# An attention and feed-forward kernel: another order of loads, maxima, normalisation and fillers in its opening

**Profile.** How to read it: one execution, slowest core, us unless ns; L and a number is a source line. 1 busy time by engine, 2 the same in 40 slices (tenths; PEclk the granted TensorE clock), 3 DMA queues, 4 the chain that set the end, 5 groups by cost and what they waited for, 6 DMA issues and landing times.

```text
span 610.5 us, 11040 instructions; the slowest of 8 cores (607.5 to 610.8 us)
## 1 busy us (share of the span) xinstructions
PE 524.2 (86%) x3586; PEld 399.5 (65%) x3586; DVE 417.5 (68%) x1216; ACT 404.5 (66%) x792; POOL 264.1 (43%) x465
## 2 busy tenths in 40 slices
PE   0797989899899999999899899999997979686756
PEld 0366868567787777878777678777785868352225
DVE  2958643587679678777778877957656873637963
ACT  1393455567757857866876774784687746689780
POOL 2000235339646736726744864673682221106100
PEclk9997989899999999999999999999998979969998
DMA  8202001000200200200110010010253000000000
GB/s 223 93 2 104 2 28 78 2 2 0 105 1 2 105 1 2 103 1 2 63 43 1 0 37 1 2 37 1 78 173 139 1 1 1 2 1 0 1 0 17
DMA packets 5752, 22.16 MB, mean 36 GB/s; under 512 B 1216, under 2 KB 2368, under 8 KB 4288
## 3 DMA queue, kind: packets, MB, share of 16 engines
q1 hardware_dynamic: 5168, 20.88, 10.1%
q10 hardware_dynamic: 528, 0.59, 0.5%
HBM read 21.21 MB, written 0.26 MB: 35 GB/s over the span
## 4 chain that ended last, share of the span: by engine, by line
issue 26%; PE 23%; ACT 18%; DVE 11%; POOL 7%; POOLq 6%; DVEq 5%; ACTq 3%; DMA 1%; SPq 0%
PE pS L864 9%; PE pM L864 7%; ACT pT_cross L701 4%; POOL kx L465 4%; ACT xp L641 4%; PE pO L864 4%; DVEq L1372 3%; ACTq L644 2%; DVE bnst_k L1358 2%; ACT stage L607 2%; POOLq L476 2%; POOLq L474 2%; ACT nat L579 2%; DVE w16m L1347 1%; DMA ident<-ident_in 1%
## 5 line engine op out<-in xcount | busy, mean ns | idle before, releaser
L864 PE MATMUL pO<-pT_cross,v 128*128 128x256 f32 (+3 forms) x442 | 93.8, 363 | 0.0
L455 POOL TENSOR_SCALAR nat<-nat,minus_n,rstd_n 128x128 f32<-128x128 f32 x184 | 85.8, 482 | 4.4 <-issue 4.4
L864 PEld LDWEIGHTS pO<-pT_cross,v 128*128 128x128 f32 (+1 forms) x442 | 76.7, 192 | 8.0
L579 ACT ACTIVATE nat<-pM,gsp 128x256 f32<-128x256 f32 x82 | 36.2, 462 | 66.3 <-PE pM L864 64.4
L864 PE MATMUL pS<-kx,qk 128*128 128x512 f16 (+1 forms) x384 | 71.4, 336 | 7.2 <-POOL kx L465 4.8
L968 PE MATMUL pT<-ident,xp 128*128 128x128 f32 (+1 forms) x480 | 66.6, 279 | 2.3 <-ACT pT_cross L579 1.8
L864 PEld LDWEIGHTS pS<-kx,qk 128*128 128x128 f16 x384 | 35.0, 99 | 45.0 <-POOL kx L465 6.7
L641 ACT ACTIVATE xp<-pS,nmx,expscale 128x1601 f32<-128x1601 f32 x32 | 54.0, 1687 | 13.6 <-DVE nmx L1269 13.4
L1371 DVE TENSOR_REDUCE mx<-pS 128x1 f32<-128x1601 f32 x32 | 58.1, 1815 | 6.7 <-PE pS L864 6.6
L968 PEld LDWEIGHTS pT<-ident,xp 128*128 128x128 f32 (+1 forms) x480 | 56.3, 144 | 4.7 <-issue 2.7
L864 PE MATMUL pM<-w16m,ctx_space 128*128 128x256 f16 (+1 forms) x456 | 57.8, 276 | 1.0 <-ACT stage L607 0.6
(11 more groups left out here) (296 smaller groups left out, 1157.1 us busy)
## 6 DMA issues: line engine op xcount, KB each, us to landing
wraw<-wg SPq DMA_DIRECT2D x8, 1024.0 KB, 4.8
wraw<-wp SPq DMA_DIRECT2D x8, 512.0 KB, 5.7
nat<-factors SPq DMA_DIRECT2D x1, 2048.0 KB, 9.5
nat<-ctx_t SPq DMA_DIRECT2D x2, 800.5 KB, 11.3
w16m<-wsyn SPq DMA_DIRECT2D x1, 1024.0 KB, 4.8
w16m<-wout SPq DMA_DIRECT2D x1, 1024.0 KB, 7.4
stage<-w_small ACTq DMA_DIRECT2D x1, 512.0 KB, 6.8
wraw<-w_small SPq DMA_DIRECT2D x2, 256.0 KB, 8.7
```

Source lines behind the costliest of these rows:

```text
L455: i = pool.tensor_scalar(rows_[:, r, :], rows_[:, r, :], minus_n[:, r:r + 1], rstd_n[:, r:r + 1], ALU.add, ALU.mult)
L579: return act.activation(o, i, ACT.Copy, scale=scale)
L864: i = pe.matmul(o, a, b, start=first and n == 0, stop=last and n == len(pairs) - 1, skip_group_check=lax)
```

**Starting point.**

| | before |
|---|---|
| time, median of 3 runs (lowest to highest) | 619.34 us (615.72 to 656.73) |
| span of the profiled execution, slowest of 8 cores | 610.8 us (607.5 to 610.8) |
| span shown on the page | 610.5 us |
| median of die 0, of die 1 | 608.9 us, 610.2 us |
| busy share of PE, DVE, ACT, POOL | 86%, 68%, 66%, 43% |
| 0 to 11 us: PE, DVE, ACT busy | 0, 0, 0 us |
| 11 to 22 us: PE, DVE, ACT busy | 2.16, 7.67, 3.73 us |
| 22 to 29 us | 7.00, 6.39, 3.89 us |
| 29 to 40 us | 10.97, 6.26, 7.79 us |

**Task.**

```python
x = x + xattn(layernorm(x), ctx)          # 16 heads of 128: self- and cross-attention, fp8 rounding
#   inside: ln_out = ln(layernorm(x)) * ln_w + ln_b     <- a second normalisation of the tokens
#           xq = fp8(ln_out / in_scale), for the four input scales q, qx, k, v
#           q, k, v, qx = xq @ weights;  kx, vx = ctx @ w_kv_x
x = x + ffn(layernorm(x), factors)
x = x + linear_attention(layernorm(x), ctx)  # 16 heads of 16
#   inside: k = ctx @ Wk.T + bk;  v = ctx @ Wv.T + bv
#           k' = relu(k @ Wkf.T) * mask;  kv = sum over rows of k' v
x = x + sparse_ffn(layernorm(x))          # ternary weights, top 10% of 1024
```

**Modification.** The two context halves are loaded first, on the SyncE queue. The tokens, the identity and the columns of parameters move to the ScalarE queue, behind the small weights; the small block-diagonal weights (`bd_sb`, eight loads) move from the ScalarE queue to the SyncE queue, behind the first package of weights. The tokens have a semaphore of their own. VectorE takes the maximum of the first half, the tokens' first statistics, the maximum of the second half, then the first normalisation; the second one's statistics and scaling stand behind the first and the second piece of the context's low part. TensorE transposes the tokens behind the second of the four chunks. The fillers are one, one and three matmuls on the identity and the tokens in place of six on `bd_sb`. ScalarE's four scaled copies of the tokens come after chunks 1 and 3 and, for two, in the second tile of the features.

```diff
-            for dst, src in [(xres[:, 0, :, :], x...), (colv[:], cols), (ident[:], ident_in)]:   # SyncE queue
-                sp_.dma_start(dst, src).then_inc(early_in, 16)
             for k in range(KC):
                 sp_.dma_start(full_ctx[:, k * T:k * T + T], ctx_t[:, k * T:k * T + T]).then_inc(ctx_in[k], 16)
             load_package(0)
             ...
+            sp_.wait_ge(pool_ok, 1)
+            for h in range(8):
+                sp_.dma_start(bd_sb[LD * h:LD * h + LD, :, LF * h:LF * h + LF], wf).then_inc(bd_in, 16)
             for p in range(1, PACKAGES):
                 load_package(p)
@@ GpSimd
-            pool.wait_ge(early_in, 16 * NEARLY)
-            x_rsqrt()
             x_rsqrt()
             pool.wait_ge(ltop_ready, 1)
             pool.tensor_tensor(lroot[:], ltop[:], root_col[:], ALU.pow).then_inc(lroot_ready, 1)
+            x_rsqrt()
@@ ScalarE
+            def token_block(c):
+                for k in range(KC):
+                    b = 6 * k + IN_BLOCK[c]
+                    i = copy(xs[:, c, k * S:k * S + S], xT[:, k, :], inv_in[:, b:b + 1])
+                i.then_inc(xs_ready, 1)
             act.dma_start(stage[:].rearrange("p a n -> p (a n)"), w_small[:, 1:3]...).then_inc(small_in, 16)
+            act.dma_start(xres[:, 0, :, :], x.rearrange("(s p) h -> p s h", p=P)).then_inc(x_in, 16)
+            for dst, src in [(ident[:], ident_in), (colv[:], cols)]:
+                act.dma_start(dst, src).then_inc(early_in, 16)
             act.wait_ge(pool_ok, 1)
-            for h in range(8):
-                act.dma_start(bd_sb[LD * h:LD * h + LD, :, LF * h:LF * h + LF], wf).then_inc(bd_in, 16)
             ...
-            act.wait_ge(t_full[0], seen.next(t_full[0]))
-            for k in range(KC):
-                i = act.activation(xT[:, k, :], pT[0][:, k * S:k * S + S], ACT.Identity, ...)
             act.wait_ge(ctx_scaled, 1)
             ...
             for c in range(4):              # the keys' four chunks
                 ...
-                for k in range(KC):
-                    b = 6 * k + IN_BLOCK[c]
-                    i = copy(xs[:, c, k * S:k * S + S], xT[:, k, :], inv_in[:, b:b + 1])
-                i.then_inc(xs_ready, 1)
+                if c == 1:
+                    ...                     # xT from pT[0], as above
+                if c in (1, 3):
+                    token_block(c // 2)
             for t in range(TT + 2):
                 ...
                     if t == 1:
                         i.then_inc(w_hi, 1)
+                        token_block(2)
+                        token_block(3)
@@ TensorE
+            def warm_up(n):
+                for _ in range(n):
+                    pe.matmul(pS[:, 3, :], ident[:], flat(xres[:, 0, :, :]), start=True, stop=True)
+            pe.wait_ge(x_in, 16)
             pe.wait_ge(early_in, 16 * NEARLY)
             pe.wait_ge(pool_ok, 1)
+            warm_up(1)
             pe.wait_ge(lsquares_ready, 1)
             pe.matmul(pM[:, 0:2], ones[:], lsquares[:], start=True, stop=True).then_inc(lsquares_full, 1)
-            pe.wait_ge(xn_ready, seen.next(xn_ready))
-            turn_x(xn)
+            warm_up(1)
             pe.wait_ge(ctx_top_ready, 1)
             pe.matmul(pO[:, 0:1], ones[:], wmax[:, 0, 0:1], start=True, stop=True).then_inc(ctx_top_full, 1)
-            pe.wait_ge(bd_in, 16 * 8)
-            stay_busy(WARM)
+            warm_up(3)
             pe.wait_ge(small_ready, 1)
             for c in range(4):
                 ...
+                if c == 1:
+                    pe.wait_ge(xn_ready, seen.next(xn_ready))
+                    turn_x(xn)
+            pe.wait_ge(bd_in, 16 * 8)
@@ VectorE
-            dve.wait_ge(early_in, 16 * NEARLY)
             dve.wait_ge(pool_ok, 1)
-            layernorm(xres[:, 0, :, :], xn)
-            statistics_x(xn)
-            dve.wait_ge(lsquares_full, 1)
-            ts(ltop[:], pM[:, 0:2], TINY, ALU.max).then_inc(ltop_ready, 1)
-            apply_x(xn, xn)
-            dve.sem_inc(xn_ready, 1)
             context_maxima(0)
+            dve.wait_ge(x_in, 16)
+            statistics_x(xres[:, 0, :, :])
             context_maxima(1)
             dve.drain()
             dve.tensor_reduce(wmax[:, 0, 0:1], wmax[:, 0, 6:8], AX.X, ALU.max)
             dve.drain().then_inc(ctx_top_ready, 1)
-            ...                             # linv from lroot: now behind ctx_scaled
+            dve.wait_ge(early_in, 16 * NEARLY)
+            dve.wait_ge(lsquares_full, 1)
+            ts(ltop[:], pM[:, 0:2], TINY, ALU.max).then_inc(ltop_ready, 1)
+            apply_x(xres[:, 0, :, :], xn)
             dve.wait_ge(ctx_top_full, 1)
             ...                             # ctx_top, cinv
             dve.drain().then_inc(ctx_scaled, 1)
             ...
             for n, (lo, hi) in enumerate(CTX_PIECES):
                 ...
                 if n == 0:
                     ...
+                    statistics_x(xn)
+                if n == 1:
+                    apply_x(xn, xn)
+                    dve.sem_inc(xn_ready, 1)
```

More of the change, by code:

```diff
@@ L255, in build @@
         pS_all = pS[:, :, :].rearrange("p a b -> p (a b)")
-        early_in, small_in, late_in = sem("early_in"), sem("small_in"), sem("late_in")
+        early_in, small_in, late_in, x_in = sem("early_in"), sem("small_in"), sem("late_in"), sem("x_in")
         ctx_in = [sem(f"ctx_in{k}") for k in range(KC)]
@@ L261, in build @@
         raw_in = [sem(f"raw{j}_in") for j in range(2)]
-        NEARLY, NLATE = 3, 7
+        NEARLY, NLATE = 2, 7
         pool_ok = sem("pool_ok")
@@ L403, in load_package @@
                     sp_.dma_start(wraw[p % 2][:, WMAIN:], wp[p - 2]).then_inc(raw_in[p % 2], 16)
-            for dst, src in [(xres[:, 0, :, :], x.rearrange("(s p) h -> p s h", p=P)), (colv[:], cols), (ident[:], ident_in)]:
-                sp_.dma_start(dst, src).then_inc(early_in, 16)
             for k in range(KC):
@@ L719, in _ @@
             act.wait_ge(early_in, 16 * NEARLY)
-            act.wait_ge(t_full[0], seen.next(t_full[0]))
-            for k in range(KC):
-                i = act.activation(xT[:, k, :], pT[0][:, k * S:k * S + S], ACT.Identity, bias=col["ln_b"][:, k:k + 1], scale=col["ln_w"][:, k:k + 1])
-            i.then_inc(t_free[0], 1)
-            act.drain()
             act.wait_ge(ctx_scaled, 1)
@@ L738, in _ @@
                 act.drain().then_inc(lk_ready, 1)
-                for k in range(KC):
-                    b = 6 * k + IN_BLOCK[c]
-                    i = copy(xs[:, c, k * S:k * S + S], xT[:, k, :], inv_in[:, b:b + 1])
-                i.then_inc(xs_ready, 1)
+                if c == 1:
+                    act.wait_ge(t_full[0], seen.next(t_full[0]))
+                    for k in range(KC):
+                        i = act.activation(xT[:, k, :], pT[0][:, k * S:k * S + S], ACT.Identity, bias=col["ln_b"][:, k:k + 1],
+                                           scale=col["ln_w"][:, k:k + 1])
+                    i.then_inc(t_free[0], 1)
+                    act.drain()
+                if c in (1, 3):
+                    token_block(c // 2)
             for t in range(TT + 2):
@@ L1463, in _ @@
             dve.drain().then_inc(ctx_scaled, 1)
+            dve.wait_ge(lroot_ready, 1)
+            ts(linv[:, 0:2], lroot[:], 1.0 / TOP, ALU.mult)
+            dve.drain()
+            dve.reciprocal(linv[:, 2:4], linv[:, 0:2])
+            dve.drain()
             def small_parts(c):
```

**Outcome.** Change in run time: +0.73%.

The changed kernel took 622.23 us (median of 11 runs, 616.76 to 624.76) beside 618.41 us for the kernel before (median of 11 runs, lowest 614.69). The ratio is 1.0073, with a 95% interval of 1.0043 to 1.0102: slower by 0.7%, where 612 us was forecast.

A forecast was written before the change was run, and what follows sets the result against it. The opening was taken as bound by a chain of waits, not a busy engine. From about 617 to 618 us, first features about 6 us earlier, shifting all eight groups, gave 612 us, range 606.5 to 617.

The forecast's parts named there:

- everything later hangs on the first features: Opening: first features run at 39.92 us and all later work follows, so a microsecond won here is won at the end.
- the context's landing would then bind: Opening: with normalisations out of the way, the maxima wait for the context, second half at about 14 us; high parts 4 to 5 us earlier.
- the 2.1 us forecast: Opening, from maximum to high parts: 1.7 us to the scale plus 0.4 us for the first normalisation ahead of it.
- The second gain, from fewer fillers: Ahead of the chunks: half the filler passes end near 22 us, not 28.3 us, so chunks start some 6 us earlier.
- The 6 us themselves: End of the opening: first features near 34 us, about 6 us earlier, with the eight groups shifting along.
- The forecast of 18 us: Opening: high parts start at about 18 us, 4 to 5 us earlier than 22.83 us.
- The way to the other side: Chunks and first group: low clock from fewer fillers, moved token copies and late small loads eat the 6 us, lose 2 more: 621 us.

**Why the prediction was wrong.**

**That everything later hangs on the first features** was right. The first projection follows the first features by 12.2 us on every core of both kernels, so what the opening gains or loses reaches it whole.

**That the context's landing would then bind** was the step that failed. It put the second half at about 14 us, and that was right: 13.8 us on the slowest core. But it asked only when the context lands, not when the tokens do, although the change loads them behind 512 KB of small weights and puts their statistics between the two maxima. On the slowest core they landed 16.7 us after their issue (7.5 us before) and VectorE, which works in order, waited 5.9 us, 4.1 us of them with the second half in place. The columns of parameters landed at 19.4 us. TensorE's first two fillers (2.05 us each, where each of the three ahead of the features took 0.94 us) waited for them and so stood ahead of the matmul that finishes the context's maximum. The prediction put these fillers at nothing. From both maxima to the high parts it took 3.6 us, in place of 1.6 us before and the 2.1 us forecast; with the tokens' loads put back in front, which lets the first two fillers end early, it took 2.1 us. The high parts began at 23.9 us in the mean, not at 18.

The Trainium skill, in DMA: Bandwidth & Descriptors, section "Issuing engines are not separate DMA queues", says that loads started by different engines end on the same 16 DMA engines and interleave. The traces agree. In the changed kernel the 256 KB of tokens on the ScalarE queue landed 0.2 us ahead of the first 1 MB of weights on the SyncE queue, on each of the eight cores. Moved to the head of a queue, the tokens took about the same time on either: 7.1 us on the SyncE queue and 7.2 us on the ScalarE queue, on the slowest cores, where they took 16.7 us behind the small weights.

**The second gain, from fewer fillers,** was sized by the wrong end. It took six fillers ahead of the chunks as the bound and forecast an earlier start of the chunks by 6 us with the same distance to the features. The six fillers were read as ending at 28.3 us; the row has them end at 28.9 us (21.97 + 6.89). The chunks began only 0.2 us earlier, and the distance to the features grew from 11.2 to 13.6 us, because VectorE, with the second normalisation between the low parts, delivered the sums for the scales late. TensorE takes those sums, and behind them three fillers (2.8 us, in both kernels), ahead of the features. That normalisation was counted, but only against the chunks and not against these sums. From the high parts to the features the change was worth 0.7 us (17.6 to 16.9 us).

**The 6 us themselves** were too large even without the late tokens. With the tokens' loads put back in front and the rest of the change kept, the features came 2.7 us earlier than in the kernel before: 1.9 us from high parts that began at 19.1 us in the mean, and the 0.7 us. The forecast of 18 us was near that, but it was counted from 22.83 us, the slowest core of the traced execution; the mean of the eight cores was 21.0 us.

**The way to the other side** came out near in its number, 621 us, and by luck: it had the clock low in the chunks and the moved token copies and late small loads delaying the first group. The chunks of the changed kernel ran at the upper level (granted clock 1.00 from 26 us to the fall at 49 to 53 us), and with the idle stretch filled the cost behind the first projection went although the token copies stayed. The spell at the lower clock that did cost time lies later, around the first projection. TensorE stands idle for 3.8 us ahead of the first projection in both kernels, and the granted clock falls to 1.2 GHz there. Over the 40 cores of the five traced kernels that leave this stretch idle, the length of this spell at 1.2 GHz goes by when the fall comes: 2.0 us or more ahead of the first projection, 6.8 us (24 cores); 0.5 to 1.9 us ahead, 13.7 or 20.5 us (11 cores); 0.4 us ahead or later, 3.4 us (5 cores). In the traced run of the kernel before all eight cores are in the first set; in that of the changed kernel four are in the second. These long spells go with the new order of the work and not with the places of the loads: with the loads moved alone, all eight cores stayed at 6.8 us, and with the tokens' loads put back in front of the new order, three of eight still had 13.7 us. A spell of 13.7 us makes the way to the exponentials about 4 us longer, one of 20.5 us 7 to 9 us, and the slowest of eight cores sets the time. The Trainium skill says in TensorE: Matmul & The Clock Gate, section "What's actually happening", that the lower level is the default and activity releases it; here TensorE was busy for 3.67 us or more in each 4 us and the clock still stayed low on one core up to 73 us.

**The main cause of the measured outcome** is then two things. The first is the new places of the loads, which made the tokens late and the first features with them. With the tokens, identity and columns loaded first again and all the rest of the change kept, the first features came at 36.0 us in place of 40.8 us (38.7 us before), and the kernel was at 0.9953 (0.9932 to 0.9973) of the time before, where the whole change is at 1.0073. With the places of the loads alone on the kernel before, it was at 1.0105 (1.0076 to 1.0134). The second is the longer spells at the lower clock, which came with the new order of the work. With four filler matmuls in the idle stretch and nothing else, the changed kernel came to 0.9977 (0.9957 to 0.9997), its mean core from 614.3 to 611.0 us and its slowest from 619.6 to 613.5 us.

The same fillers help the kernel before as well: its mean core went from 610.0 to 607.9 us, its slowest from 614.2 to 611.1 us, and it came to 0.9931 (0.9913 to 0.9949). So, of the 5.4 us by which the change made the slowest core longer, 3.0 us are gone when both kernels have the stretch filled, and 2.4 us stay, about the 2.3 us by which the first features are late there. Of the 4.3 us on the mean core, 1.2 us go and 3.1 us stay.

Both repairs together gave 0.9915 (0.9880 to 0.9949). Most of that is the filled stretch, which is no part of the change. Beside the kernel before with its stretch filled too, the first features came 2.2 us earlier and the mean core was 2.4 us shorter (605.6 against 607.9 us). That is what the new order was worth with its loads left alone, where 6 us were forecast; the two ratios to the kernel before do not separate such a difference.

**What stays open.** Why the falls come nearer to the first projection in the changed kernel was not isolated. The later start alone is not it, since three cores had the longer spell with features at 35.7 to 36.6 us, earlier than before; the early fillers, the chunks with the transposes between them and the moved copies changed together, and each kernel has one traced execution. A part of it is chance from run to run (609 to 623 us for single cores of the changed kernel, 605 to 616 us before). The fillers also helped the kernel before (0.9931), which was not seen to have spells over 6.8 us in its one trace; its timed runs had single cores at 614 to 616 us that were not traced.

**What to carry to other kernels.**

When a load is put first, work out when every other load lands that the in-order engines ask for before the result; moving the 512 KB load behind the tokens instead of ahead of them only changed which one came at 16 to 21 us. Follow the chain to the last consumer: with the tokens' loads in front the chunks started 4.7 us earlier and the features only 2.7 us, because another engine's sums, taken later in the same queue, were what the next stage waited for. Compare a repair with the kernel before that has the same repair: here the fillers alone shortened that one by 0.7%. When all cores must finish, look at the spread of the cores and not at their mean: in the changed kernel, filling a 3.8 us idle stretch of TensorE took 3 us from the mean core and 6 us from the slowest.

**What the runs showed of the hardware.**

- One idle stretch of TensorE, 3.8 us long on every core, was followed by spells at 1.2 GHz of 3.4, 6.8, 13.7 or 20.5 us, by how far ahead of the first projection the fall came. Eight small filler passes (3.70 us for the four matmuls) removed the fall there on all 24 traced cores of the three kernels that had them.
- The clock falls moved rather than vanished: with that stretch filled, the first fall behind it came at 57 to 63 us on three of the 24 cores and at 76 to 104 us on the others, and the mean granted clock of a core was 0.965 to 0.982 (0.965 to 0.970 in the kernel before).
- 33 KB of parameters, fourth in the ScalarE queue behind 512, 256 and 64 KB, landed 17.2 us after their issue on the slowest core; the first 1 MB of weights on the other queue took 16.5 us. Second in the SyncE queue, behind the tokens alone, the parameters took 4.6 to 7.8 us in the kernel before.
